# Global attention core: scores in triples of banks in a ring of six, one exponential of 1536 columns for each, output projection in the idle accumulator bank

### What is the reference?

```python
def sdpa(q, k, v, mask):          # 16 heads of 8, 4 key heads repeated 4 times
    scores = einsum('bhqd,bhkd->bhqk', q, k) / sqrt(HD)
    scores = where(mask, scores, -1e30)       # global: causal
    probs = softmax(scores, axis=-1)
    return einsum('bhqk,bhkd->bhqd', probs, v)
...
return merge_heads(sdpa(q, k, v, causal)) @ wo
```

### What was edited?

The eight banks become one tensor. The 288 pieces of the global core are cut into 96 triples instead of 144 pairs, without regard to units; triples use banks 0 to 2 and 3 to 5 in turn, and one exponential of 1536 columns is taken for each, into a ring of 12 pieces in SBUF (as large as before). PE issues the scores of triple m + 1 when the exponential of triple m - 1 is done, and then the values of each unit whose last piece is in triple m - 1. The accumulators move to banks 6 and 7; the output projection of a chunk takes the one of them that is idle, and the next tile that needs that bank waits for its residual addition. The output projection and residual of the second chunk come 4 units later. The local core keeps its pairs. The masks are still two instructions of 1024 columns; each waits for the triple that holds its last piece.

```diff
@@ -1204,6 +1204,7 @@
 
         UG, UL = len(units(0)), len(units(1))
         base_u, base_o = (0, UG), (0, len(tiles(0)))
+        NTR = 4 * UG // 3
         per_chunk = (NQT // 2, NLT)
 
         def span_of(n, o):
@@ -1224,11 +1225,101 @@
 
             return {u: o // per_chunk[n] for u, o in ends(n).items() if (o + 1) % per_chunk[n] == 0}
 
-        D_VALUES, D_COPY, D_NORM, D_OUT, D_SUM = 1, 2, 5, 9, 10
-
-        def pe_core(pe, n):
+        D_VALUES, D_COPY, D_NORM, D_SUM = 1, 2, 5, 10
+
+        def d_sum(n, c):
+
+            return 14 if (n, c) == (0, 1) else D_SUM
+
+        def triple_of(s):
+
+            return s // 3
+
+        def out_bank(c):
+
+            u = {c: u for u, c in chunk_ends(0).items()}[c] + d_sum(0, c) - 1
+            return (units(0)[u][0] if u < UG else len(tiles(0))) - 1
+
+        wo_after = [out_bank(c) for c in range(NCH)]
+
+        def ring(s, n):
+
+            at = CH * (s % 12)
+            return work[:, at:at + n * CH]
+
+        def pe_global(pe):
+            U, TL, done_at = units(0), tiles(0), {}
+            for u, c in chunk_ends(0).items():
+                done_at[u + d_sum(0, c) - 1] = c
+
+            def scores(m):
+                if m == 0:
+                    pe.wait_ge(parts_ready, NIT)
+                if m == 1:
+                    pe.wait_ge(v_copied, 1)
+                if m >= 2:
+                    pe.wait_ge(exp_done, m - 1)
+                for s in range(3 * m, 3 * m + 3):
+                    kv, (o, kt) = s % 4, U[s // 4]
+                    b, t, _ = TL[o]
+                    if kv == 0 and kt == 0 and o % per_chunk[0] == 0:
+                        if t == 0:
+                            pe.wait_ge(k_in[b], 64)
+                        pe.wait_ge(q_in[o // per_chunk[0]], 64)
+                    r, q0 = slice(32 * kv, 32 * kv + 32), 128 * t
+                    ins = pe.matmul(bank[s % 6].rearrange("p (h q) -> p h q", h=4),
+                                    k_rows[0][r, b, 128 * kt:128 * kt + 128], q_rows[r, b, :, q0:q0 + 128],
+                                    start=True, stop=True)
+                ins.then_inc(scores_ready, 1)
+
+            def values(u):
+                o, kt = U[u]
+                b, t, nk = TL[o]
+                if kt == nk - 1:
+                    pe.wait_ge(masked, 2 * (o + 1))
+                else:
+                    pe.wait_ge(exp_done, triple_of(4 * u + 3) + 1)
+                if kt == 0 and o >= 2:
+                    pe.wait_ge(osb_ready, o - 1)
+                    if o - 2 in wo_after:
+                        pe.wait_ge(resid_ready, NCH * 2 + wo_after.index(o - 2) + 1)
+                for kv in range(KVH):
+                    ins = pe.matmul(bank[6 + o % 2][32 * kv:32 * kv + 32, :], vt[0][:, NQT * b + kt, kv, :],
+                                    ring(4 * u + kv, 1), start=(kt == 0), stop=(kt == nk - 1))
+                ins.then_inc(pv_done, 1)
+
+            def outputs(c):
+                pe.wait_ge(on_ready, c + 1)
+                pe.wait_ge(osb_ready, wo_after[c] + 1)
+                pe.matmul(bank[6 + wo_after[c] % 2][:, :], wts["g_o"][:, :], o_rows[c % 2], start=True, stop=True)\
+                    .then_inc(wo_ready, 1)
+
+            scores(0)
+            scores(1)
+            u = 0
+            for m in range(1, NTR + 1):
+                if m + 1 < NTR:
+                    scores(m + 1)
+                while u < len(U) and triple_of(4 * u + 3) == m - 1:
+                    values(u)
+                    if u in done_at:
+                        outputs(done_at[u])
+                    u += 1
+            outputs(NCH - 1)
+
+        def act_global(act):
+            for m in range(NTR):
+                act.wait_ge(scores_ready, m + 1)
+                if m >= 4:
+                    act.wait_ge(pv_done, (3 * m - 10) // 4 + 1)
+                b = 3 * (m % 2)
+                act.activation(ring(3 * m, 3).rearrange("p (k c) -> p k c", k=3), banks[:, b:b + 3, :],
+                               ACT.Exp, scale=HD ** -0.5).then_inc(exp_done, 1)
+
...
                 G = NCH * n + c
                 dve.wait_ge(wo_ready, G + 1)
                 dve.wait_ge(x_kept if n == 0 else x_added, NCH)
-                dve.tensor_tensor(X[:, tok(c)], X[:, tok(c)], bank[6 + G % 2][:, :], ADD).then_inc(resid_ready, 1)
-
-            for u in range(len(U) + D_SUM):
+                b = 6 + (G if n else wo_after[c]) % 2
+                dve.tensor_tensor(X[:, tok(c)], X[:, tok(c)], bank[b][:, :], ADD).then_inc(resid_ready, 1)
+
+            sum_at = {u + d_sum(n, c): c for u, c in done_at.items()}
+            for u in range(len(U) + D_SUM + 1):
                 if u - D_COPY in E:
                     copy_out(u - D_COPY, E[u - D_COPY])
                 if n == 0 and u < len(U) and u in E:
                     for hp in range(2):
-                        dve.wait_ge(exp_done, 2 * u + hp + 1)
-                        v = probs[(2 * u + hp) % RING].rearrange("p (k h q) -> p k h q", k=2, h=4)
+                        dve.wait_ge(exp_done, triple_of(4 * u + 2 * hp + 1) + 1)
+                        v = ring(4 * u + 2 * hp, 2).rearrange("p (k h q) -> p k h q", k=2, h=4)
                         dve.tensor_tensor(v, v, causal, MUL).then_inc(masked, 1)
                 for part in range(4):
                     if u - D_NORM - part in done_at:
                         weigh(done_at[u - D_NORM - part], part)
-                if u - D_SUM in done_at:
-                    residual(done_at[u - D_SUM])
+                if u in sum_at:
+                    residual(sum_at[u])
 
 
         r2w, r2b, firstw, ids = wts["r2_w"], wts["r2_b"], wts["first"], wts["ids"]
```

More of the change, by code:

```diff
@@ L174, in build @@
                and name != "m1_w2"}
-        two = [stack.enter_context(nc.psum_tensor(f"banks{i}", [128, 2, CH], f32)) for i in range(4)]
-        bank = [two[i // 2][:, i % 2, :] for i in range(8)]
+        banks = stack.enter_context(nc.psum_tensor("banks", [128, 8, CH], f32))
+        bank = [banks[:, i, :] for i in range(8)]
         eps = sb("eps", [128, 3])
@@ L1036, in fetch_q @@
                 if n == 1 and c == 0:
-                    sp.wait_ge(scores_ready, 2 * UG)
+                    sp.wait_ge(scores_ready, NTR)
                 for g in range(4):
@@ L1230, in pe_core, with pe_local @@
+        def act_global(act):
[6 more added lines that the diff above has]
+                               ACT.Exp, scale=HD ** -0.5).then_inc(exp_done, 1)
+        def pe_local(pe):
+            n = 1
             U, TL, done_at = units(n), tiles(n), chunk_ends(n)
-            wo = wts["g_o" if n == 0 else "l_o"]
+            wo = wts["l_o"]
@@ L1241, in scores @@
                 if u == 0:
-                    if n == 1 and hp == 0:
+                    if hp == 0:
                         for k in range(16):
@@ L1246, in scores @@
                 else:
-                    pe.wait_ge(exp_done, 2 * (base_u[n] + u) + hp - 1)
+                    pe.wait_ge(exp_done, NTR + 2 * u + hp - 1)
                 q0 = o // per_chunk[n] % 2 * CH + at
-                k0 = 128 * kt if n == 0 else q0
                 for kv in (2 * hp, 2 * hp + 1):
-                    if n == 1:
-                        pe.matmul(bank[kv][:, 0:4 * w].rearrange("p (h q) -> p h q", h=4), band_b[0:w, :],
-                                  spread(ident_b[0:w, 0:w], 1, 4), start=True, stop=False)
+                    pe.matmul(bank[kv][:, 0:4 * w].rearrange("p (h q) -> p h q", h=4), band_b[0:w, :],
+                              spread(ident_b[0:w, 0:w], 1, 4), start=True, stop=False)
                 for kv in (2 * hp, 2 * hp + 1):
                     r = slice(32 * kv, 32 * kv + 32)
-                    ins = pe.matmul(bank[kv][:, 0:4 * w].rearrange("p (h q) -> p h q", h=4), k_rows[n][r, b, k0:k0 + 128],
-                                    q_rows[r, b, :, q0:q0 + w], start=(n == 0), stop=True)
+                    ins = pe.matmul(bank[kv][:, 0:4 * w].rearrange("p (h q) -> p h q", h=4), k_rows[n][r, b, q0:q0 + 128],
+                                    q_rows[r, b, :, q0:q0 + w], start=False, stop=True)
                 ins.then_inc(scores_ready, 1)
@@ L1263, in values @@
                 w = span_of(n, o)[1]
[L1264 to L1267, removed]
+                pe.wait_ge(exp_done, NTR + 2 * (u + 1))
                 if kt == 0 and o >= 2:
@@ L1271, in values @@
                     pe.wait_ge(v_copied, n + 1)
-                tile = NQT * b + kt if n == 0 else o
                 for kv in range(KVH):
                     p = probs[(2 * u + kv // 2) % RING]
-                    ins = pe.matmul(bank[4 + o % 2][32 * kv:32 * kv + 32, 0:4 * w], vt[n][:, tile, kv, :],
+                    ins = pe.matmul(bank[4 + o % 2][32 * kv:32 * kv + 32, 0:4 * w], vt[n][:, o, kv, :],
                                     p[:, kv % 2 * CH:kv % 2 * CH + 4 * w], start=(kt == 0), stop=(kt == nk - 1))
@@ L1287, in pe_core @@
             scores(0, 1)
```

(16 more changed lines are left out.)

### Where does the old version spend its time?

One profiled execution on the slowest core, in us unless ns is written; L12 is line 12 of the kernel. 1 busy time (PEld: TensorE's weight loads), 2 busy tenths in 40 slices (PEclk: granted clock), 3 DMA queues, 4 the chain that ended last, 5 costly groups with the idle time before them and its releaser, 6 DMA issues.

```text
span 828.9 us, 12074 instructions
## 1 busy us (share of the span) xinstructions
PE 616.4 (74%) x4620; PEld 349.2 (42%) x4620; DVE 528.5 (64%) x971; ACT 412.1 (50%) x570; POOL 166.0 (20%) x148
## 2 busy tenths in 40 slices
PE   4936587667699999766899989935869947139891
PEld 2413576445588778313222222201423315127770
DVE  8999899779788768659452365135933565203775
ACT  2650000046377777654899989933446615103330
POOL 6622000056410000302000000002110000552654
PEclk9985798776899999888799999976979967559996
DMA  4001500200000000604620000000263100161530
GB/s 171 0 0 16 143 4 4 115 0 2 0 1 2 0 1 2 248 1 127 202 78 1 5 28 19 2 26 0 77 200 130 52 26 0 54 200 48 180 112 32
DMA packets 32085, 47.87 MB, mean 58 GB/s; under 512 B 13271, under 2 KB 18201, under 8 KB 31225
## 3 DMA queue, kind: packets, MB, share of 16 engines
q1 hardware_dynamic: 28397, 36.21, 13.5%
q0 software_dynamic: 3632, 10.90, 3.9%
HBM read 34.56 MB, written 10.34 MB: 54 GB/s over the span
## 4 chain that ended last, share of the span: by engine, by line
PE 44%; DVE 30%; issue 8%; ACT 7%; DMA 4%; SPq 3%; POOL 3%; POOLq 0%; ACTq 0%; DVEq 0%
PE banks L1275 6%; PE banks L1256 6%; ACT work L1308 4%; PE banks L223 4%; PE banks L224 4%; PE banks L225 4%; PE banks L1438 4%; PE banks L1448 3%; DVE work L295 3%; PE banks L1252 2%; DVE work L294 2%; PE banks L785 2%; POOL x_sorted L1527 2%; SPq L1057 1%; PE banks L265 1%
## 5 line engine op out<-in xcount | busy, mean ns | idle before, releaser
L1308 ACT ACTIVATE work<-banks 128x1024 f32<-128x1024 f32 (+2 forms) x192 | 173.4, 952 | 35.8 <-PE banks L1256 34.2
L1256 PE MATMUL banks<-half 32*128 32x512 f32 (+2 forms) x384 | 89.2, 487 | 14.6 <-POOL half L1001 6.7
L1275 PE MATMUL banks<-work,arena 128*32 128x512 f32 (+2 forms) x768 | 96.7, 576 | 2.9 <-DVE work L1345 2.3
L1256 PEld LDWEIGHTS banks<-half 32*128 32x128 f32 x384 | 35.5, 185 | 110.6 <-ACT work L1308 83.0
L1345 DVE TENSOR_TENSOR work<-work,cst 128x1024 f32<-128x1024 f32 x32 | 38.0, 1222 | 65.5 <-ACT work L1308 65.5
L862 ACT ACTIVATE arena<-banks,w_m_b 128x512 f32<-128x512 f32 x80 | 55.2, 691 | 42.6 <-PE banks L225 42.6
L223 PE MATMUL banks<-half 128*128 128x512 f32 x160 | 67.0, 419 | 3.5 <-ACT half L866 2.0
L224 PE MATMUL banks<-half 128*128 128x512 f32 x160 | 64.8, 405 | 0.0
L225 PE MATMUL banks<-half 128*128 128x512 f32 x160 | 64.6, 404 | 0.0
L923 DVE TENSOR_TENSOR arena<-arena,banks 128x512 f32<-128x512 f32 x64 | 44.0, 687 | 25.2 <-ACT arena L862 24.0
L846 DVE TENSOR_TENSOR half<-arena,half 128x512 fp32r<-128x512 f32 x74 | 52.9, 720 | 3.6 <-ACT half L872 2.2
(11 more groups left out here) (276 smaller groups left out, 1267.4 us busy)
## 6 DMA issues: line engine op xcount, KB each, us to landing
half<-q_parts SPq DMA_DIRECT2D x32, 256.0 KB, 3.8
q_parts<-half SPq DMA_DIRECT2D x16, 256.0 KB, 4.2
arena<-arena SPq DMA_DIRECT2D x64, 64.0 KB, 2.1
arena<-in_rope SPq DMA_DIRECT2D x2, 1536.0 KB, 8.5
half<-k_parts SPq DMA_DIRECT2D x16, 128.0 KB, 3.4
x_sorted<-in_empty SPq DMA_DIRECT2D x1, 1950.0 KB, 14.3
arena<-x_sorted SPq DMA_DIRECT2D x15, 130.0 KB, 4.0
w_m_w<-in_m_w SPq DMA_DIRECT2D x1, 1280.0 KB
```

The lines of the kernel that those rows point to most:

```text
L1256: ins = pe.matmul(bank[kv][:, 0:4 * w].rearrange("p (h q) -> p h q", h=4), k_rows[n][r, b, k0:k0 + 128], q_rows[r, b, :, q0:q0 + w], start ...
L1275: ins = pe.matmul(bank[4 + o % 2][32 * kv:32 * kv + 32, 0:4 * w], vt[n][:, tile, kv, :], p[:, kv % 2 * CH:kv % 2 * CH + 4 * w], start=(kt ...
L1308: act.activation(p, two[hp][:, :, 0:4 * w], ACT.Exp, scale=HD ** -0.5).then_inc(exp_done, 1)
```

### What were the times without the change?

| | |
|---|---|
| time, median of 3 runs | 830.89 us |
| the profiled execution | 830.72 us, span 828.9 us |
| PE, DVE, ACT busy over the span | 616.4 us (74%), 528.5 us (64%), 412.1 us (50%) |
| first exponential of the global core starts | 396.6 us |
| last values of the global core end | 547.0 us |
| 410 to 430 us: PE, ACT, DVE busy, granted clock | 19.24, 19.31, 8.30 us of 20, 1.00 |
| 450 to 470 us: PE, ACT, DVE busy, granted clock | 19.27, 19.39, 3.77 us of 20, 1.00 |
| 396 to 410 us: PE, ACT, DVE busy, granted clock | 12.15, 11.61, 7.05 us of 14, 0.72 |

### What was expected?

PE set the pace of the global core before; with triples ACT would (5.5 us per four triples against PE's 5.2). The terms -17 + 11 + 1 + 2 = -3 us gave 828 us, range 820 to 836.

### Did it help?

The kernel now needs 0.67% more time.

The changed kernel takes 838.83 us (median of 8 runs, 835.72 to 841.16) beside 833.76 us of the kernel before (8 runs, 830.35 to 838.37): a ratio of 1.0067, 95% interval 1.004 to 1.0094. It is slower, by about 5.6 us. The profiled execution took 837.95 us, its span is 836.1 us; busy are PE 612.1 us, DVE 529.0 and ACT 406.6.

What follows compares the result with a forecast made beforehand.

Steps and rivals of the forecast that it cites:

- The gain of the triples: Global core: 96 triples replace 144 pairs, three pieces in the 0.48 us of two; up to 17 us less.
- The long exponential: Global core, ACT: 512 columns more cost 0.43 us, so 96 exponentials of 1.38 us are 132 us busy.
- The masks' waits: Diagonals: in 10 of 16 tiles both masks start after one exponential; about 1.2 us lost each, 11 us over nine.
- The last tile: End of the global core: the last tile's masks end 1 us later than before.
- 11 + 2 + 1 = 14 us: Mask losses at diagonals: 11 us over nine tiles, 2 us over the other six, 1 us at the last tile.
- The danger named: Global core scores: three row groups take 0.7 us, not at once; core 144 us, end near 840 us with mask stalls.
- The output projection: Output projection in the global core: its bank is free in time, so it changes nothing.

### Why was the prediction wrong?

Forecast was 828 us, 3 us under the 830.9 of the runs at hand, with a range up to 836. Measured were 838.8 us beside 833.8, 5 us more. Below, the core is the time from the first exponential of global attention to its last values (150.4 us before, 158.7 after); a pair or a triple is the two or three banks of scores that one exponential takes; and a diagonal is the last block of a tile, which VectorE (DVE) multiplies with the causal masks.

The main cause of the slower time is the order of PE at the diagonal: values are issued right behind the scores that follow their own exponential, so PE waits for DVE's causal masks, 18.1 us in sum where it waited 2.3, and ScalarE runs out of scores, 22.8 us inside the core. With the masks left out, the changed kernel took 0.983 of the kernel before and ScalarE waited 3.4 us; with that order alone put into the kernel before, which keeps its pairs, it took 1.0185. A second, smaller cause is the clock of PE, which fell to half behind some of these waits.

- **The gain of the triples** was forecast at 17 us: three score matmuls on different row groups in the time of two, exponentials 5.8 us shorter in sum, and all 11.0 us of ScalarE's waits gone. The mechanism came: three take 0.50 us, the scores fell from 68.9 to 50.7 us and the exponentials to 132.3 us (forecast 132). Without masks the core took 133.8 us instead of 150.4. That these 16.6 us are so near to 17 is in part luck, since they hold what the masks cost the kernel before: against the pairs without masks, 148.2 us, the gain is 14.4. The Trainium skill, page "TensorE: Matmul & The Clock Gate", section "Part 3: Packing small matmuls — row/col tiling", has small matmuls run concurrently when each has a row group of its own; the 0.50 us for three agree.
- **The long exponential.** 1536 columns take a median of 1.452 us (mean 1.468) and 1024 took 1.023 on average: 0.43 to 0.45 us for 512 columns more, the slope that was forecast. The Trainium skill gives 0.833 ns for an element ("ScalarE: Activation LUTs", section "What ACT_TABLE_LOAD costs"); 0.429 us / 512 = 0.84 ns agrees.
- **The masks' waits.** The mechanism was in the forecast: in 10 of 16 tiles both masks start only after the exponential that holds three of the unit's pieces, and ScalarE then loses "about 1.2 us". At full clock it lost 1.23 us, at 448, 515 and 528 us of the changed kernel's trace. The last tile, forecast to end 1 us later, ended 3.6 us after its last exponential where it was 2.5 before.
- **The step that failed** is the size of that term, 11 + 2 + 1 = 14 us over the tiles at one fixed price. The masks cost the triples 158.7 - 133.8 = 24.9 us of the core, and 20.5 us by the medians of the timed runs with and without them. The term was worked out with all matmuls at the clock of the kernel before. But PE stood idle 1.7 to 1.8 us at four of these waits, and the granted clock fell to half behind each; it fell twice more, at about 461 and 502 us, behind waits of 0.76 us. Eight value matmuls then took up to 1.93 us instead of 1.06, and ScalarE lost 1.9 to 2.5 us behind the four long waits (2.47, 2.28, 1.86, 2.36). The values rose from 78.0 to 87.0 us.
- **What the clock is worth.** With matmuls that nobody reads put into the waits, the clock stayed at 1.00 from 430 us on, the values fell to 79.3 us, the core from 158.7 to 152.2 us, and the kernel took 1.0017 of the one before (0.9985 to 1.0049) instead of 1.0067. So in these two profiles the clock's part is 6.5 us; between the medians of the timed runs it is 4.2 us. It differs between executions: in another profile of the changed kernel the core took 154.3 us, with 14 us at half clock between 410 and 510 us where the first had 28. With the clock held the kernel is about as fast as the one before and not clearly faster or slower: the waits use up the gain without the fall of the clock.
- **The rest of the miss** is 4.8 us, from the 147.4 us forecast for the core (150.4 - 3) to the 152.2 with the clock held. By the rows it splits so: 1.0 us of the 11.0 that the forecast took away lay ahead of the first exponential, outside the core; 2.5 us of ScalarE's waits are there without masks too, where the forecast had none (1.25 us in the first 8 us, mostly at half clock, and three of 0.4 us, each behind the matmuls of an output projection); and 1.3 us are left for the masks, 14.3 us of waits where 11 + 2 were forecast. The added matmuls themselves have a share in that: at three diagonals they ran past the end of the masks by about 0.4 us, and ScalarE waited 1.6 us there instead of 1.3. So has the start of that core, where ScalarE waited 1.33, 1.14 and 1.14 us at half clock.
- **The danger named** in the prediction, three row groups taking 0.7 us and a time of 840 us, gives nearly the measured time by a cause that isn't there: three took 0.50 us.
- **The output projection** in the idle accumulator bank was forecast to change nothing. PE's waits for others in the core are all for masks, exponentials and the start; none names its bank. Its matmuls hold the scores up by about 0.4 us of ScalarE's time, and waits of 0.40 to 0.46 us stand in the kernel before as well.

In the changed kernel the granted clock went from 1.00 to 0.50 behind an idle PE at 413 us and came back at about 420 us, after PE had been busy without a gap from 413 us on. The Trainium skill says on the page "TensorE: Matmul & The Clock Gate", section "Part 1: The HAM clock gate (the "warmup" mystery)", that "the default state is throttled, and activity releases the throttle", and the trace agrees.

### What carries over to other kernels?

When an exponential and the product that uses it have a third engine's step between them (here a mask), keep at least one more block of scores between the two in PE's order, and look at what the last block of a tile waits for, not at the average unit. Moved one triple of scores back, the values of the diagonals made the changed kernel 5.9 us faster (835.29 us for 841.21). When a forecast adds a wait of PE of a microsecond or two, price what follows at the lower clock as well, as a range: the wait can be paid again in the matmuls behind it, but behind waits of 1.8 us the clock fell in one execution and stayed in another. A later place in the order can move the wait elsewhere: with the values one triple back 14.1 of ScalarE's 19.7 us of waits were for a place in the ring, where all had been for scores. A longer ring is the next thing to try; no run here has one.

### What did the runs show of the hardware?

- Idle PE of 1.79 us was followed by a granted clock of 0.50 from about 413 us on. Idle PE of 1.18 us at 446 us was not: the values behind it took 1.06 us. The length of a wait alone doesn't decide it: in a second execution of the same kernel waits of 1.81 and 1.80 us were followed by a clock of 1.00, and in both executions it fell to half behind a wait of 0.76 us. In the kernel with the values of the diagonals one triple later, where the waits are shorter (0.55 to 1.20 us ahead of the fall at 477 us), it fell too, to 0.74 over 20 us.
- Adding 68 matmuls of 128x512 (16.8 us of PE time) to a kernel took its core from 158.7 to 152.2 us, since they stood where PE waited.
- The same code ahead of the core ended at different times: the first exponential started between 396.6 and 402.3 us in eight profiles, as large a spread as the effect of the change.
